# Writing out the slot loop of four engines as straight code in a recurrent-and-ternary layer kernel

## The edit

The loop of `run` is dropped; its slots are written out as the others are. The slot's number is then a Python integer for every slot, so that the values of the waits and the addresses of the ring's tiles are constants. No step of a slot, no order and no buffer changes.

```diff
         def run(eng, slot, tail, ahead=None):
 
 
-            for s in range(FIRST, LOOP0):
-                if ahead:
+            for s in range(FIRST, LAST + 2):
+                if ahead and s < LOOP0:
                     ahead(s)
-                slot(s, s % BODY)
-            with eng.Fori(LOOP0 // BODY, LOOP1 // BODY) as step:
-                for j in range(BODY):
-                    slot(step * BODY + j, j)
-            for s in range(LOOP1, LAST + 2):
                 (tail if s >= N else slot)(s, s % BODY)
```

## The program it belongs to

```python
x = L0_attn_x                                  # (2, 8192, 512) f32
# 1: gated recurrence
n = layernorm(x)
z = sigmoid(n @ W_z + b_z)                     # fast and slow halves, 256 + 256 columns
h = scan(1 - z, z * (n @ W_h + b_h))           # h[t] = (1 - z[t]) * h[t-1] + z[t] * htilde[t]
x = x + layernorm(sigmoid(h @ W_g + b_g) * h)
# 2: ternary product
n = layernorm(x) @ H                           # H: Hadamard, 512 x 512
q = clip(round(n / scale), -8, 7) * scale      # scale = max|n| of the row / 7
x = x + layernorm(q @ ternary(weight).T)
```

## The kernel as it stood

| | |
|---|---|
| device time, median of 3 | 1340.65 us |
| the profiled execution: time, span | 1337.8 us, 1335.9 us |
| TensorE matmul busy | 1258.3 us (94%) |
| VectorE busy | 1135.8 us (85%) |
| ScalarE busy | 1043.8 us (78%) |
| GpSimd busy | 1009.9 us (76%) |
| granted TensorE clock, mean | 0.993 |
| instruction DMA (queue 14) | 142 packets, 1.16 MB |

### Profiler output for the unedited kernel

The page is one execution under the profiler, slowest core; times in us unless marked ns, Lnnn a source line. Parts: engine busy times, 40 slices in busy tenths (PEclk is TensorE's granted clock), DMA queues, the critical chain, the costliest instruction groups (busy, mean ns, idle before and its releaser), DMA issues.

```text
span 1335.9 us, 27163 instructions
## 1 busy us (share of the span) xinstructions
PE 1258.3 (94%) x6769; PEld 632.3 (47%) x6769; DVE 1135.8 (85%) x2644; ACT 1043.8 (78%) x1846; POOL 1009.9 (76%) x2097
## 2 busy tenths in 40 slices
PE   3999999999999999999999999999999999999985
PEld 1445555454545545454454544544454544555442
DVE  6878999988979889897998989889898998998775
ACT  5657888887878878787887878788787887887776
POOL 1226888887878878787887878878787887888744
PEclk9999999999999999999999999999999999999998
DMA  7533455554554645555654555544555554453211
GB/s 233 138 104 76 95 126 132 127 112 104 136 121 115 140 99 113 120 126 116 137 119 93 134 116 130 127 114 102 124 121 119 133 130 96 87 107 76 68 56 64
DMA packets 363080, 153.11 MB, mean 115 GB/s; under 512 B 326684, under 2 KB 329128, under 8 KB 362920
## 3 DMA queue, kind: packets, MB, share of 16 engines
q1 hardware_dynamic: 360280, 148.50, 48.1%
q10 hardware_dynamic: 2640, 3.15, 0.7%
HBM read 38.08 MB, written 33.55 MB: 54 GB/s over the span
## 4 chain that ended last, share of the span: by engine, by line
PE 85%; issue 7%; ACT 3%; DVE 2%; DMA 1%; POOL 1%; ACTq 1%; SPq 0%; POOLq 0%; DVEq 0%
PE bankG L1111 25%; PE bankZ L1111 23%; PE bankH L1111 22%; PE bankF L1142 7%; PE bankY L1156 4%; PE bankK L1197 2%; PE bankK L1198 2%; DMA y<-in_W_zs 1%; ACT squares_out L674 1%; DVE x_split L1009 1%; DVE h_lo L913 1%; ACT squares_out L669 1%; ACT x_split L683 0%; DMA qT<-q 0%; DMA xT<-tT 0%
## 5 line engine op out<-in xcount | busy, mean ns | idle before, releaser
L1111 PE MATMUL bankZ<-xT,wz_hi 128*128 128x512 f16 x1024 | 306.4, 381 | 6.3 <-DMA xT<-tT 4.7
L1111 PE MATMUL bankH<-xT,wh_hi 128*128 128x512 f16 x1024 | 304.7, 379 | 0.0
L1111 PE MATMUL bankG<-h_hi,wg_hi 128*128 128x512 f16 x512 | 195.6, 382 | 32.2 <-DVE h_lo L913 32.2
L604 ACT ACTIVATE bankG<-bankG,raw_biases,inverse_scales 128x512 f32<-128x512 f32 x128 | 96.0, 750 | 136.0 <-PE bankG L1111 136.0
L1111 PE MATMUL bankG<-h_hi,wg_lo 128*128 128x512 f16 x512 | 195.7, 382 | 0.0
L1111 PE MATMUL bankG<-h_lo,wg_hi 128*128 128x512 f16 x512 | 195.6, 382 | 0.0
L1111 PE MATMUL bankZ<-xT,wz_lo 128*128 128x512 f16 x512 | 195.1, 381 | 0.0
L1111 PE MATMUL bankH<-xT,wh_lo 128*128 128x512 f16 x512 | 194.0, 379 | 0.0
L514 POOL TENSOR_SCALAR q<-q_plus_magic 128x512 bf16<-128x512 f32 x118 | 176.6, 1496 | 0.0
L1111 PEld LDWEIGHTS bankH<-xT,wh_hi 128*128 128x128 f16 x1024 | 100.3, 98 | 121.1 <-issue 0.6
L1002 DVE TENSOR_TENSOR_SCAN h_scaled<-one_minus_z,h_scaled,bankH 128x512 f32<-128x512 f32 x120 | 152.6, 1271 | 0.6
(11 more groups left out here) (179 smaller groups left out, 3038.5 us busy)
## 6 DMA issues: line engine op xcount, KB each, us to landing
x_ring<-in_x SPq DMA_DIRECT2D x32, 1024.0 KB, 5.7
out_dram<-x_ring SPq DMA_DIRECT2D x128, 256.0 KB, 2.2
xT<-x_split SPq DMA_TRANSPOSE x124, 3.2
tT<-t_split SPq DMA_TRANSPOSE x118, 3.1
qT<-q SPq DMA_TRANSPOSE x118, 2.5
raw_g<-in_W_g SPq DMA_DIRECT2D x1, 1024.0 KB, 5.9
x_ring<-in_weight ACTq DMA_DIRECT2D x1, 1024.0 KB, 5.3
y<-in_W_zf ACTq DMA_DIRECT2D x1, 512.0 KB, 7.5
```

The source lines that it names most:

```text
L604: nc.scalar.activation(pG[:, :], pG[:, :], ACT.Sigmoid, bias=raw_b[:, 2, b:b + 1], scale=inv[:, 2:3]).then_inc(gate_ready, 1)
L1111: last = nc.tensor.matmul(ps[:, :], *operands[n], start=n == 0, stop=n == 3 * NB - 1)
```

## On the chip

The kernel now needs 3.0% less time.

The kernel with all slots written out takes 1299.32 us (median of 4 runs, 1299.13 to 1299.78), against 1340.6 us for the kernel before. The ratio is 0.9695 with a 95% interval of 0.9678 to 0.9712: 41.3 us, 3% faster. The profiled execution took 1299.3 us with a span of 1297.2 us.

What follows compares the result with a forecast made beforehand. TensorE was taken to bound the kernel, at 9.517 us a slot; 1340.65 less 37.3 us lost around the loop's jumps gave 1303.4, up to 1309 if clock dips stay in part. Predicted 1303.5 us, range 1300.5 to 1309.5.

Steps and rivals of the forecast that it cites:

- 37.3 us go between slot 31 and slot 127: TensorE over these 96 slots: 950.93 us should become 913.6 at 9.517 us a slot, so all 37.3 us go.
- the pauses reach TensorE through ScalarE: At 11 loop jumps ScalarE stands 5 us; the wait passes over VectorE to the gate product, 30.4 us on TensorE.
- the first instructions have to be fetched anew after any jump: At the loop's jumps back: best reading of the pauses, issue pieces of 3.15 and 1.88 us; straight code has none.
- the slow products behind some pauses go too: Gate products behind some pauses: twelve matmuls take 4.08 us, usually 2.76, at a lower clock; the remaining 7 us go.
- a straight stream keeps up with its fetches: Written-out slots: no gaps, as in the straight slots before the loop; added instruction bytes are small beside 115 GB/s.
- the rival: All engines in straight code: 3 us fetch stalls once in four slots, 66 us more, 1369 us; slower by over 0.2%: 0.03.
- the base of the sum: Whole kernel: 1340.65 us before, from which the 37.3 us were taken to give 1303.4 us.

## Afterwards

### Why the prediction was right in its mechanism and wrong in its size

**What the loss is.** The main cause of the 41 us is settled: at each of the loop's 11 jumps back, ScalarE stood some 5 us (52.6 us in all) while code was fetched again (four instruction packets start in each of these pauses), and TensorE, which is the bound, waited 30.4 us through it. Whether ScalarE stands depends on where its loop lies in its code. With that one loop moved to another place, and nothing written out anywhere, the kernel took 1299.99 us, and the instruction packets between 302 and 1190 us fell from 118 to 66; with a hint for the jump at the head of each pass it took 1300.09; with only ScalarE written out 1300.05; with the three others written out and ScalarE looping 1336.36. The change as made, 1299.32, brings under 1 us more than any of the three that cure ScalarE alone or by the hint. The kernel before took 1339.4 and 1339.14 us beside these runs.

**That 37.3 us go between slot 31 and slot 127** was right to 0.1 us. The gate products of these two slots start 950.93 us apart before and 913.60 (301.92 to 1215.52) after.

**That the pauses reach TensorE through ScalarE** was right. With only ScalarE written out VectorE still paused 11 times, by 1.5 us each, and TensorE did not wait once between 302 and 1190 us.

**That the first instructions have to be fetched anew after any jump** was too wide. TensorE and GpSimd make the same 11 jumps in the kernel before without a pause of their own that the trace shows, and ScalarE makes them without one when its loop is moved. What the position does is open. Counted in the trace, a pass has 267 instructions on ScalarE, 283 on VectorE, 233 on GpSimd and 885 on TensorE, matmuls included. In the kernel before, ScalarE's second pause, 1.88 us, comes at the fourth instruction behind the jump. With the loop moved, the first instruction behind the jump starts 0.24 to 0.26 us after the branch, and the fourth follows without a pause. The runs have two places of this one loop, one with the pauses and one without; what sets them apart was not shown. VectorE's 283 paused for 1.2 to 1.6 us a jump, and TensorE's 885 not at all; where VectorE's loop lies, and why TensorE's goes free, no run here tests.

**That the slow products behind some pauses go too** was right. In the profiled execution of before, TensorE fell to half its clock three times behind such pauses (a granted clock of 0.50 at 397 to 399, 636 to 638 and 875 to 877 us), each time just after it had stood for 2.6 to 3.0 us; behind the other eight pauses, of the same 2.6 to 3.0 us, it did not (1.00). The twelve matmuls took 4.03 to 4.08 us behind the three and 2.76 behind the eight. The prediction took 2.76 for the usual; undisturbed they take 2.59. This accounts for the 6.9 us that TensorE's waits of 30.4 us leave over of the 37.3: 4.4 us on the three slow products, 1.2 on the four matmuls behind each of them, and 8 times 0.17. The windows of the kernel before around the three (the clock is the third number from the end):

```profile
386.00:401.00 15.00, 12.38 (x60) 5.87 (x59) 9.28 (x22) 9.46 (x17) 8.65 (x18) 0.89 0.37 86
```

```profile
636.00:638.00 2.00, 2.00 (x6) 0.69 (x5) 2.00 (x5) 1.53 (x3) 1.92 (x5) 0.50 0.70 133
...
872.00:876.00 4.00, 2.88 (x10) 1.21 (x11) 3.97 (x11) 3.82 (x7) 3.67 (x8) 0.80 0.58 111
```

Between 302 and 1216 us of the kernel after, the granted clock is 1.00 throughout, and so it is with the hint for the jump and with only ScalarE written out.

**That a straight stream keeps up with its fetches** was right: between 302 and 1190 us 97 instruction packets (1.12 MB) come in, and in the 96 slots no engine stands longer than 0.5 us at a time with nothing to wait for, and the rival (a stall of 3 us on each engine once in four slots, 1369 us) did not come.

**The step that failed is the base of the sum.** It took the 37.3 us of one profiled execution from the median of other executions: 1340.65 - 37.3 is 1303.4 us, with a lower bound of 1300.5, and 1299.32 was measured. Three terms were missing. The first and largest: the profiled execution took 1337.8 us, 2.85 less than the median 1340.65. Its clock was 0.993, while 20 later runs of the same kernel have 0.990 to 0.992. One thousandth of the clock over 1337 us is 1.3 us, so by this estimate the usual execution loses some 1.3 to 4 us more to the lower clock behind the pauses, and the change takes that away as well. Part of the 2.85 is chance: the later runs have medians of 1339.4 (13) and 1339.14 us (7), so the median of three was some 1.3 us high, and from a base of 1339.3 the same sum would have given 1302.0, inside the range. The second: the opening was 2.03 us shorter in the profiled execution after (the first gate product compared, that of slot 31, starts at 301.92 against 303.95 us). That is most likely no gain of the change: the code up to slot 23 is the same, 2.03 us were already there at 140 us, and in the four other kernels run this product starts anywhere from 302.1 to 303.5 us. Over all six the last of the first weights takes 10.5 to 11.7 us to land and the first twelve matmuls 4.24 to 5.28 us. The third: the end took 0.66 us longer (81.68 against 81.02). And the gap between span and time was 0.2 us larger. The sum closes: 37.33 + 2.85 + 2.03 - 0.66 - 0.2 is 41.35, and 1340.65 - 1299.32 is 41.33. It closes because it compares the same two executions; only its first terms are explained. The range, too, left only 3 us below the forecast, although the price of the pauses was known from one execution alone, and the three timed runs of before (1338.97 us and more) all lay above that execution.

### What to carry to other kernels

When an engine stands once per pass of a loop with nothing to wait for, look at "issue" right behind the branch and at where the body lies in the engine's code. Count the body with its semaphore instructions: ScalarE's 267 had been taken for some 200 without them. Placing the loop's head, or a hint for the jump, brought here what writing out the whole loop brought, to within 1 us and without the code. Which engine's pause counts is read from the chain of waits: 5 us on ScalarE were the whole loss, 1.5 us on VectorE none of it. When a saving is worked out from one profiled execution, take it from that execution's own time, then ask by its granted clock whether it was a usual one: a pause that sometimes drops the clock (here behind 3 of 11) costs more in the median than in a profile that had few drops.

### What was not expected of the hardware

- ScalarE's loop of 267 instructions pauses or not by its position in the code alone: 5 us a jump against none.
- With a hint the code of the loop was hardly fetched at all: 13 packets between 302 and 1190 us, where the kernel before had 118. With ScalarE's loop moved there were 66.
- The pauses make the time unsteady. The kernels that have them spread over 4.4 to 7.8 us (1337.46 to 1341.83 in 13 runs; 1333.2 to 1340.97 in 10 with ScalarE alone looping), the four kernels that have none over 0.4 to 0.9 us, in 4 runs each.
